# Attention loop of a two-layer graph kernel: one-hots made node by edge in fp16 and turned over by TensorE, the weight sums of all 49 blocks kept in one PSUM bank

**Profile.** How to read it: one execution, slowest core, us unless ns; L and a number is a source line. 1 busy time by engine, 2 the same in 40 slices (tenths; PEclk the granted TensorE clock), 3 DMA queues, 4 the chain that set the end, 5 groups by cost and what they waited for, 6 DMA issues and landing times. The chain is left out here.

```text
span 3611.8 us, 59603 instructions
## 1 busy us (share of the span) xinstructions
PE 2939.7 (81%) x11648; PEld 1500.4 (42%) x11649; DVE 2479.0 (69%) x4591; ACT 1625.9 (45%) x6212; POOL 1891.1 (52%) x1929
## 2 busy tenths in 40 slices
PE   4977767777677774999989999999999999999640
PEld 2432222222222222888864444444444444444210
DVE  4643333333333334555559999999999999999999
ACT  2530000000000001222239999999999999999410
POOL 1017777777777771111135555555555555555456
PEclk9997787777777776999999999999999999999865
DMA  2447777777777772444459898888989889888347
GB/s 87 146 144 207 207 208 207 208 207 206 208 207 208 208 207 90 151 152 148 145 213 314 310 313 310 311 309 311 311 308 311 307 311 311 312 308 313 97 123 214
DMA packets 263475, 828.03 MB, mean 229 GB/s; under 512 B 35237, under 2 KB 35239, under 8 KB 263402
## 3 DMA queue, kind: packets, MB, share of 16 engines
q0 software_dynamic: 197504, 693.22, 59.4%
q1 hardware_dynamic: 58910, 121.60, 10.4%
q10 hardware_dynamic: 7020, 12.80, 0.9%
HBM read 750.45 MB, written 77.83 MB: 229 GB/s over the span
## 5 line engine op out<-in xcount | busy, mean ns | idle before, releaser
L1064 POOL DMA_INDIRECT kv<-kv_d,src_t x880 | 828.2, 941 | 677.4 <-PE psw L1204 510.4
L822 POOL DMA_INDIRECT rows<-y_d,src_t x880 | 844.1, 959 | 486.7 <-issue 244.6
L1085 ACT ACTIVATE kv<-kv,wgt 128x64 f32<-128x64 f32 x4400 | 1096.9, 334 | 0.0
L1201 PE MATMUL psa<-kv,hot 128*128 128x512 f32 x1760 | 863.4, 613 | 29.2 <-ACT kv L1085 28.0
L909 PE MATMUL pss<-rows,hot 128*128 128x512 f16 x1760 | 556.9, 447 | 276.0 <-DMA rows<-y_d,src_t 252.5
L1110 DVE TENSOR_TENSOR kv<-kv,ps_q 128x1024 f32<-128x1024 f32 x440 | 534.6, 1215 | 35.8 <-PE ps_q L1185 20.7
L1123 DVE TENSOR_REDUCE score<-kv 128x16 f32<-128x1024 f32 x440 | 533.5, 1212 | 0.0
L1007 ACT ACTIVATE var<-var 128x512 f32<-128x512 f32 x2 | 1.3, 629 | 1134.9 <-DVE var L994 1134.9
L1201 PEld LDWEIGHTS psa<-kv,hot 128*128 128x128 f32 x1760 | 303.6, 189 | 396.1 <-issue 386.9
L1185 PE MATMUL ps_q<-sums,hotT 128*128 x1760 | 454.9, 381 | 0.0
L843 DVE TENSOR_SCALAR rd<-psc 128x1 f32 (+1 forms) x49 | 7.8, 159 | 547.0 <-PE psc L911 547.0
(11 more groups left out here) (185 smaller groups left out, 3550.8 us busy)
## 6 DMA issues: line engine op xcount, KB each, us to landing
kv_d<-o_sb SPq DMA_DIRECT2D x49, 512.0 KB, 2.9
rows<-y_d,src_t POOLq DMA_INDIRECT x880, 3.7
kv<-kv_d,src_t POOLq DMA_INDIRECT x880, 5.3
y_d<-y SPq DMA_DIRECT2D x49, 256.0 KB, 2.0
x_d<-x_sb SPq DMA_DIRECT2D x49, 256.0 KB, 3.2
h_d<-h SPq DMA_DIRECT2D x49, 256.0 KB, 3.4
h1b<-h_d SPq DMA_DIRECT2D x49, 256.0 KB, 2.7
x1b<-x_d SPq DMA_DIRECT2D x49, 256.0 KB, 4.0
```

Source lines behind the costliest of these rows:

```text
L822: pool.indirect_dma_start(rows[:, u, g, :], None, y_d[0:N, :], bass.IndirectOffsetOnAxis(src_t[:, m:m + 1], 0)).then_inc(rows_in[u], 16)
L1064: pool.indirect_dma_start(kv[:, u, g, :], None, kv_d[0:N, :], bass.IndirectOffsetOnAxis(src_t[:, m:m + 1], 0)).then_inc(rows_in[u], 16)
L1085: last = nc.scalar.mul(v, v, wgt[:, u, g * HEADS + h:g * HEADS + h + 1])
L1201: nc.tensor.matmul(pss[:, ds(par, D)], hot[:, u, g, :].bitcast(F32), kv[:, u, g, D:2 * D], start=False, stop=(g == G - 1), skip_group_chec ...
```

**Timings so far.**

- median of three runs (lowest, highest): 3612.53 us (3610.95, 3612.53)
- the profiled execution: its own time: 3613.78 us
- its span, first to last instruction: 3611.8 us
- busy over the span: PE, PEld, DVE, ACT, POOL: 81%, 42%, 69%, 45%, 52%
- `attend`: first and last multiply (L1110): 1869.2 and 3355.6 us
- GB/s in the middle of `attend`: about 310

**Reference program.**

```
Q, K, V = h @ Wq, h @ Wk, h @ Wv            # 8 heads of 64
score = exp(clip(sum_d(K[src] * Q[dst]) / 8, -5, 5))     # one per edge and head
wV    = segment_sum(V[src] * score, dst)    # 512 per node
Z     = segment_sum(score, dst)             # 8 per node
h_attn = wV / (Z + 1e-6)
```

**Patch.** The one-hot is now made the other way round. `prepare` rounds the target places of all edges to fp16 on ACT and writes them to DRAM (`rel_d`, edges in a row). In `attend` SP loads them back, four steps at a time and with the same row on all 128 partitions (`rel16`, 256 KB a load, two halves in turn). DVE compares this row with `part`, the partition's own number, and writes `hotT` (node x edge) at once in fp16. `expand` uses it directly. PE turns it over by an fp16 matmul with a fp16 identity; ACT copies the result out as `hot`, fp32, now read by `total` alone.

The sums of the weights: `parts`, its copy on ACT (L1081) and its difference on DVE (L1118) are gone. `total` multiplies `hot` with `wgt` itself, in fp32, 8 columns, at the block's own 8 columns of `psw`. All 49 blocks lie in that bank, which is zeroed once before the loop and read out once behind it. So the zeroing L1196, its wait, and the flush L1132 are gone. `open_t` holds half, begin and column of a step, in one load for PE instead of two.

```diff
 # prepare
+                        for c in range(TCH):
+                            sp.wait_ge(rounded, c + 1)
+                            sp.dma_start(rel_d[c * P:(c + 1) * P, :], rel16[:, c, :]).then_inc(rel_out, 16)
+                        sp.wait_ge(rel_out, 16 * TCH)
+                            act.wait_ge(masked, c + 1)
+                            nc.scalar.copy(rel16[:, c, :], rel[:, c, :]).then_inc(rounded, 1)
+                        nc.vector.tensor_copy(open_t[:, 0::3], par_t[:, :])
+                        nc.vector.tensor_copy(open_t[:, 1::3], new_t[:, :])
+                        then(nc.vector.tensor_scalar(open_t[:, 2::3], win[:, :], float(HEADS), None, ALU.mult))
...
 # attend: SP
+                        for n in range(2 * ITERS):
+                            if n >= 2:
+                                sp.wait_ge(hot_made, (n - 1) * (U // 2))
+                            sp.dma_start(rel16[:, n % 2, :], rows[n * part_of:(n + 1) * part_of].partition_broadcast(P)).then_inc(rel_in[n % 2], 16)
...
 # attend: ACT
                             act.wait_ge(turned, s + 1)
-                            act.wait_ge(expanded, AHEAD + s - 1)
-                            nc.scalar.copy(hotT[:, u % 2, :], ps_h[:, 0:G * P]).then_inc(copied, 1)
+                            act.wait_ge(ps_made, s + 1)
+                            nc.scalar.copy(hot[:, u, :], ps_h[:, 0:G * P]).then_inc(copied, 1)
...
-                            act.wait_ge(ps_made, s + U - 3)
-                            nc.scalar.copy(parts[:, u % 4, :, 0, :], wgt[:, u, :].rearrange("p (g h) -> p g h", g=G)).then_inc(high, 1)
...
 # attend: DVE
-                            nc.vector.tensor_tensor(hot[:, u, :, :], lane[:, :].unsqueeze(1).to_broadcast([P, G, P]),
-                                                    rel_t[:, ds(s * G, G)].unsqueeze(2).to_broadcast([P, G, P]),
+                            dve.wait_ge(rel_in[u // (U // 2)], 16 * (i + 1))
+                            nc.vector.tensor_scalar(hotT[:, u, :], rel16[:, u // (U // 2), at:at + GE], part[:, 0:1], None,
                                                     ALU.is_equal).then_inc(hot_made, 1)
...
-                            dve.wait_ge(high, s + 1)
-                            nc.vector.tensor_tensor(parts[:, u % 4, :, 1, :], wgt[:, u, :].rearrange("p (g h) -> p g h", g=G),
-                                                    parts[:, u % 4, :, 0, :].bitcast(F32), ALU.subtract).then_inc(by_dve, 1)
...
-                            nc.vector.tensor_reduce(sums[:, ds(at + D, HEADS)], psc[:, 0:2 * HEADS].rearrange("p (t h) -> p h t", t=2),
-                                                    AX, ALU.add)
                             nc.vector.tensor_copy(sums[:, ds(at, D)], pss[:, ds(par, D)])
...
+                        nc.vector.tensor_copy(sums[:, :].rearrange("p (w a) -> p w a", a=WIDTH)[:, :, D:D + HEADS],
+                                              psc[:, 0:WINDOWS * HEADS].rearrange("p (w h) -> p w h", h=HEADS))
...
 # attend: PE
+                        nc.tensor.matmul(psc[:, :], zero[0:1, 0:P], zero[0:1, :], start=True, stop=False, skip_group_check=True)
...
-                                last = nc.tensor.transpose(ps_h[:, g * P:(g + 1) * P], hot[:, u, g, :].bitcast(F32), ident[:, :])
+                                last = nc.tensor.matmul(ps_h[:, g * P:(g + 1) * P], hotT[:, u, g * P:(g + 1) * P], ident16[:, :], start=True, stop=True)
...
-                            pe.wait_ge(copied, s + 2)
+                            pe.wait_ge(hot_made, s + 1)
...
-                                pe.wait_ge(clipped, s + 2)
-                                nc.tensor.matmul(psc[:, 0:2 * HEADS], zero[0:1, 0:P], zero[0:1, 0:2 * HEADS],
-                                                 start=True, stop=False, skip_group_check=True)
...
+                            pe.wait_ge(copied, s + 2)
...
-                                last = nc.tensor.matmul(psc[:, 0:2 * HEADS], hot[:, u, g, :], parts[:, u % 4, g, :, :].rearrange("p t h -> p (t h)"),
+                                last = nc.tensor.matmul(psc[:, ds(at, HEADS)], hot[:, u, g * P:(g + 1) * P], wgt[:, u, g * HEADS:(g + 1) * HEADS],
```

More of the change, by code:

```diff
@@ L85, in build @@
         ident = sb(life, "ident", [P, P])
+        part = sb(life, "part", [P, 1])
         ones = sb(life, "ones", [P, P])
@@ L154, in _ @@
                                          fill[:, k, :]).then_inc(padded, 16)
+                        for c in range(TCH):
+                            sp.wait_ge(rounded, c + 1)
+                            sp.dma_start(rel_d[c * P:(c + 1) * P, :], rel16[:, c, :]).then_inc(rel_out, 16)
+                        sp.wait_ge(rel_out, 16 * TCH)
+                    @block.scalar
+                    def _(act):
+                        for c in range(TCH):
+                            act.wait_ge(masked, c + 1)
+                            nc.scalar.copy(rel16[:, c, :], rel[:, c, :]).then_inc(rounded, 1)
                     @block.gpsimd
@@ L1016, in attend @@
                 kv = sb(ctx, "kv", [P, U, G, 2 * D])
-                hot = sb(ctx, "hot1", [P, U, G, P], F32R)
-                hotT = sb(ctx, "hotT", [P, 2, G * P], F16)
+                hot = sb(ctx, "hot1", [P, U, G * P])
+                hotT = sb(ctx, "hotT", [P, U, G * P], F16)
+                rel16 = sb(ctx, "rel_rows", [P, 2, U // 2 * GE], F16)
+                ident16 = sb(ctx, "ident16b", [P, P], F16)
                 score = sb(ctx, "score", [P, U, G * HEADS])
                 wgt = sb(ctx, "wgt", [P, U, G * HEADS])
-                parts = sb(ctx, "parts", [P, 4, G, 2, HEADS], F32R)
                 ps_q = [pb(ctx, f"ps_q{k}", [P, G * D]) for k in range(2)]
@@ L1055, in times, with _ @@
                             at(ITERS, t - STEPS)
+                    @block.sync
+                    def _(sp):
+                        part_of = U // 2 * GE
+                        rows = rel_d.rearrange("a b -> (a b)")
+                        for n in range(2 * ITERS):
+                            if n >= 2:
+                                sp.wait_ge(hot_made, (n - 1) * (U // 2))
+                            sp.dma_start(rel16[:, n % 2, :], rows[n * part_of:(n + 1) * part_of].partition_broadcast(P)).then_inc(rel_in[n % 2], 16)
                     @block.gpsimd
@@ L1069, in _ @@
                         act.sem_inc(copied, 1)
+                        nc.scalar.copy(ident16[:, :], ident[:, :]).then_inc(ident_made, 1)
                         def copy_hot(s, i, u):
                             act.wait_ge(turned, s + 1)
[L1073 to L1074 removed]
+                            act.wait_ge(ps_made, s + 1)
+                            nc.scalar.copy(hot[:, u, :], ps_h[:, 0:G * P]).then_inc(copied, 1)
                         def weigh(s, i, u):
@@ L1184, in expand @@
                                 for k in range(2):
-                                    last = nc.tensor.matmul(ps_q[u % 2][:, g * D:(g + 1) * D], hotT[:, u % 2, g * P:(g + 1) * P],
+                                    last = nc.tensor.matmul(ps_q[u % 2][:, g * D:(g + 1) * D], hotT[:, u, g * P:(g + 1) * P],
                                                             slots[:, ds(col * 2 + k * D, D)], start=(k == 0), stop=(k == 1))
@@ L1189, in total @@
                         def total(s, i, u):
-                            [par] = load_values(mybir.EngineType.PE, par_t, s, 1, D)
-                            [new] = load_values(mybir.EngineType.PE, new_t, s, 1, 1)
+                            par, new, at = load_values(mybir.EngineType.PE, open_t, s * 3, 3, D)
+                            at = nc.s_assert_within(at, 0, (WINDOWS - 1) * HEADS, skip_runtime_bounds_check_because="a window's number times HEADS")
                             pe.wait_ge(clipped, s + 1)
```

14 lines of the change are left out of this document (9 added, 5 removed).

**Predicted.** Bound: a ring through the engines, 9.67 us per three steps, 3.22 a step, equal to DVE's own pace. Steps -37, changes of block -24, ends +2 make -59 from 3612.5: forecast 3553 us, range 3518 to 3606.

**Effect.** The edit saved 1.6% of the run time.

The changed kernel takes 3553.34 us, median of four runs (3550.78 to 3555.3), against 3612.53 us (four runs, 3610.95 to 3612.8): a ratio of 0.9837, 95% interval 0.982 to 0.9854. The forecast was 3553.

What follows compares the result with a forecast made beforehand.

Steps and rivals of the forecast that it cites:

- the ring: In `attend`, a score's way through all engines to the clip three steps on: 9.67 us, falling to 9.41.
- The small passes: PE's `total`: fp32 weight sums need two more loads and matmuls a step, 0.11 each, +0.22 us per three steps.
- (a): PE becomes the bound, an extra pass costing the whole 0.19 us: 3.31 a step, about 3615 us; chance 0.08.
- `turn` in fp16: PE's turning of the one-hot by fp16 matmuls takes 0.16 us against 0.28: -0.12 per three steps.
- The one-hot: DVE's new one-hot takes 0.17 us from start to start instead of 0.33: -0.16 per three steps.
- (b): On PE each small matmul's load waits for the previous tail, 0.35 us a pass: 3754 us; chance 0.06.
- (d): DVE's one-hot gains nothing, 0.33 us stays, one way being contention with POOL: 3578 us; chance 0.10.
- (d2): DVE's one-hot waits for the whole of a POOL gather issue, 0.26 us a step: 3590 us; chance 0.05.
- Change of block: Where a block begins in `attend`, the extra cost falls from 1.11 to 0.60 us, 48 times: -24 us.
- (f): The wait at a block's begin only moves to the copy, 1.11 us stays: 3577 us; chance 0.05.
- (e): A block's begin costs only 0.3 us and steps fall to PE's 3.10: 3522 us; chance 0.11.
- (c): Row loads come late for DVE's one-hot; gain gone at 13.0 us landing, 3718 us at 14; chance 0.05.

Runs made afterwards that it cites:

- experiment 2: Changed kernel plus one small ACT copy of `wgt` a step: between exp and the ten multiplies 3567.01 us, behind the multiplies 3553.41 us.
- sums_alone: Kernel before with only the weight sums changed (fp32 `wgt` straight into the bank of all blocks, no `parts`, old one-hot): 3585.64 us, ratio 0.9927.
- one_hot_alone: Changed kernel with the weight sums as before (`parts`, `psw` zeroed and flushed per block), so only the new one-hot: 3578.29 us, ratio 0.9902.
- no_holds_one_pass: no_holds with exp rounding the weights to fp32r, so that they are summed in one pass instead of two: 3520.89 us, ratio 0.9742.
- pool_after_clip: Changed kernel with POOL's gather issues waiting for the clip of an earlier step: 3543.29 or 3542.99 us (two kernels' times are listed together, unassigned).
- no_small_sums: Changed kernel without the weight-sum matmuls into `psw`, so outputs lack their denominators: 3512.24 us, ratio 0.9718.
- experiment 4: Changed kernel loading only the first two of 110 row blocks and rereading them, so later one-hots are wrong: 3552.51 us, ratio 0.9832.
- no_holds: Changed kernel with the clip given two tensor inputs and POOL's issues waiting for the reduce of an earlier step: 3546.64 us, ratio 0.9815.

**Why the prediction was right, and where it was not.**

The whole ring can be read for each step of a trace. The table has its undisturbed value (10th percentile over the 251 to 264 rings without a change of block between 2000 and 3280 us), the change that the prediction took and the one measured.

| stretch of the ring | before | after | taken | measured |
|---|---|---|---|---|
| clip to exp | 0.20 | 0.20 | 0 | 0 |
| exp to the first multiply on ACT | 0.36 | 0.25 | -0.11 | -0.11 |
| ten multiplies, to PE's load | 2.62 | 2.62 | 0 | 0 |
| `psa` load to `turn` load, to `expand` | 2.24 | 2.30 | +0.22 - 0.12 | +0.06 |
| `expand`, to DVE's multiply | 1.11 | 1.06 | 0 | -0.05 |
| multiply to one-hot | 2.81 | 2.73 | -0.09 | -0.08 |
| one-hot to clip | 0.33 | 0.19 | -0.16 | -0.14 |
| whole ring | 9.67 | 9.36 | -0.26 | -0.31 |

- **The bound.** Right: in after the ring holds. A copy of 0.11 in it costs 14 us, the same copy outside nothing (experiment 2); PE's 398 of 400 us did not decide.
- **The small passes**, taken at +0.22 from loads 0.11 apart: right. `sums_alone` has +0.20 for them (2.44 for 2.24), and the three loads in 0.41 show the 0.11 itself. The rival with 0.35 a pass, 3754 us, is out by that, and so is (a).
- **`turn` in fp16**, taken at -0.12: `one_hot_alone` has -0.15 (2.09 for 2.24). Both together give +0.06, as they add up to.
- **The one-hot**, taken at 0.17 from start to start: 0.193 measured, 0.278 long. The nearest rows were a good guide, a little too kind.
- **The address set ahead of `psw`**, taken at nothing: right. From PE's `psa` load to `expand` are 2.09 in `no_holds_one_pass`, which sets it, and 2.09 in `one_hot_alone`, which does not; each has two small passes a step.
- **Behind `expand`**, taken at nothing: -0.05. The prediction called the ring and DVE's own pace equal in before, at 3.22. The waits of DVE's multiply for `expand` within `attend` (us in total, times, longest), first before, then after, show that there DVE came first:

```profile
DVE kv L1110 <- PE ps_q L1185: 20.7, 49, 3.3
...
DVE kv L1136 <- PE ps_q L1210: 32.5, 113, 3.3
```

In before all 49 stand at changes of block or at the start; in a plain step `expand` was done before DVE was free. In after 87 of the 113 are in plain steps. The undisturbed distance from `expand` to the multiply is 1.06 to 1.07 in after and in every experiment, so the 1.11 of before holds 0.05 of waiting for DVE itself. The ring before was 9.62, or 3.21 a step, a little under DVE's 3.22, and the prediction counted DVE's wait in it.

- **A sign that did not separate.** By (a) or (b) DVE would wait for `ps_q` in plain steps, the prediction says. It does, though neither came true: the ring runs through that wait as well. The other sign holds, since PE's `psa` load still begins 0.13 behind ACT's last multiply in the median.
- **PE and DVE by themselves.** PE's own pace was put at 3.10; by the same working it is 2.30 + 1.02 - 0.11 - 0.16 = 3.05. DVE's was put at 2.97; it is 2.73 + 0.19 + 0.08 (clip to next multiply) = 3.00.
- **The held clip** is the step that is missing. From clip to exp are 0.27 in the mean of after and 0.21 in the mean of `pool_after_clip`, 0.06 in each ring; 10 us in time. The prediction had the rows for this, and the Trainium skill's rule beside them, and gave both to the one-hot alone, as (d) and (d2). It did not ask which other one-input operation of DVE the change would move against POOL's issues. The Trainium skill, "SBUF — State Buffer", section "Who interferes with whom", names the operations: those that may use two ports, as `tensor_scalar` does, while one with two inputs only meets GpSimd's reads. The trace agrees: the two-input clip was never held by itself. The Trainium skill has it in that section, too, that the one that comes second waits for the whole of the other's instruction. This does not hold here: clips that began in the first 0.475 us of an issue lasted 0.17 as ever.
- **The sum.** 9.67 - 0.31 + 0.06 is 9.42, or 3.14 a step, which is what was forecast (9.41). The missing +0.06 and the terms that came out 0.05 lower than taken cancel. Without the hold the time would have been 3543, still well within the range, 10 us off.
- **Change of block**, taken at 1.11 to 0.60 and 24 us: 1.13 to 0.60 over two steps, and 22.9 us over three, since the third step is a little longer in after. Rival (f) is out (no wait moved), and (e) did not come. That it was PE's load that stood against (e) is not shown: in `no_small_sums`, where PE has 20 us idle and DVE almost none, two steps still cost 0.61.
- **Transfers**, taken at about 340 GB/s and hidden: 343, and experiment 4 shows them hidden; DVE waits for a gather only once, at the start (4.0 us). Rival (c) is out.
- **Ends**, taken at +2: +1.1.

One thing stays open: why a change of block costs 0.66 (two steps) in `no_holds` against 0.60 in after. It is 3 us in all and was not followed.

**What to carry to other kernels.**

Where several engines are nearly full at once, follow one value through all of them until it releases itself, and divide by the steps that it spans: that ring, and not the fullest engine, says what an edit is worth; a small operation put once into it and once beside it proves it. Take each term from the distance between starts, since a longer operation whose successor begins as early as ever costs nothing. When an edit shifts operations in time, look at what every other operation of that engine will now begin beside, not only at the one that was edited.

**What the runs showed of the hardware.**

A one-input DVE operation that begins in the second half of POOL's issue of a gather (0.94 long), and would be over before it, ends only with that issue (the clip) or 0.05 behind it (the one-hot). In after the clip then lasts up to 0.43 instead of 0.17 and the one-hot up to 0.51 instead of 0.28. The clip is held at some starts from 0.50 us and at all from 0.54 on, the one-hot from about 0.48 on; one that begins earlier is not held, even where it runs into that stretch. With a second tensor input the same clip takes 0.17 there, unless the one-hot ahead of it is held.

The page of after counts two records for each fp32 matmul of the weight sums (line, engine, operation, count | busy us, mean ns):

```profile
L1227 PE MATMUL psw<-wgt,hot 128*128 128x8 f32 x1760 | 223.7, 235 | 0.0
```

and the page of `no_holds_one_pass` one for each fp32r matmul:

```profile
L1234 PE MATMUL psw<-wgt,hot 128*128 128x8 f32 x880 | 300.5, 412 | 0.0
```

The single record is longer (412 ns against 235), and the kernel with half as many is 26 us faster: for matmuls of 8 columns the number of passes sets the price, here 0.10 us each, and the lengths in the records do not.
